# Four edits to a four-layer graph network kernel: record refill, order of the running sums, messages in PSUM, layout of the last reduction

## The chip, the cores and the metric

The kernel runs on one core of one Trainium2 chip. The metric is the device time of one execution in microseconds; lower is better. The engines are TensorE (PE, with its weight loads as PEld), VectorE (DVE), ScalarE (ACT), GpSimd (POOL) and SyncE (SP), which here only starts transfers. PSUM is the memory that TensorE writes its products to.

## The reference

Node features x (100000 x 16) pass through four residual graph layers over the same 50000 edges. Each layer normalises x, reads the source row of every edge, forms a message, sums messages by destination and adds the result to x.

```
edge_index = jnp.stack([src, dst])
h = relu(layernorm(x));  x = x + L0(h)   # message x[src] * edge_weight * weight; plus self loop, clip
h = relu(layernorm(x));  x = x + L1(h)   # message sum_k t[e,k] * (x[dst] @ W[k]), 16 basis products per edge, summed by src
h = relu(layernorm(x));  x = x + L2(h)   # two edge convolutions of 8 outputs, by dst and by src, plus h @ Wr + bias
h = relu(layernorm(x))                   # L3:
m = silu(einsum('ei,ej,ijh->eh', x_j, edge_attr, W_msg_tp) * norm)
agg = segment_sum(m, ...) @ W_msg_lin * norm
u = silu(einsum('ni,nh,ihk->nk', h, agg, W_upd_tp) * norm) @ W_upd_lin * norm
x = x + h + u
```

## The kernel before

Once at the start the edges are sorted: each of 128 partitions owns 784 nodes, cut into blocks of 14 nodes, and the edge records are scattered by GpSimd into a table of 448 slots x 128 lanes, so that all 128 edges of one slot belong to one block of nodes. Then come four **edge stages** (`l` = 0 to 3 in `edges(l)`, one for each layer), each behind a pass over the nodes (`nodes`), and last the **update stage** (`update`, `step`), which computes u for all nodes.

An edge stage is a loop over 56 **groups** of 8 slots (G = 8), four groups to a turn (RING = 4, buffers `rows0` to `rows3` and `rec0` to `rec3`). For a group g:

- SP loads its record into `rec` (`fetch`, L359) and later writes the group's running sums to DRAM (`keep_run`, L365). Before, record g+4 is fetched behind `keep_run` of group g.
- POOL issues eight indirect transfers that fetch the source rows (`gather`, L452).
- ACT builds the one-hot row selector `at_lo` (`partition_of`: eight Abs at L730, one Relu at L740). It waits first until all sums of group g-2 are done (`summed`). Behind it, in stages 1 to 3, ACT copies the transposed features out of PSUM (L762, or L759 in stage 2) and raises `bandS`. In stage 3 it then waits for DVE's `preact` and computes the SiLU (L772), which writes the message buffer `raw`. ACT goes through all this in program order, so `partition_of` of group g+1 stands behind the SiLU of group g.
- PE transposes the rows (L577), waits for `bandS`, computes `product` 0 and 1 (L550), then the first half of `sums` of group g-1 (L541, slots 0 to 3), then `product` 2 and 3 if the stage has four parts (stages 1 and 2), in stage 2 the root products (L566), then the second half of `sums` of g-1. `product` m waits for `used`: DVE must have read product m-2. One fp32 matmul of the source is two instructions in the trace where it multiplies (L541, L550, L642, L619), so a half of `sums` is eight of them.
- DVE forms the messages of group g in `raw`, multiplies them out into `spread` (`spread_out`, L1085), and keeps the running sums of group g-1 (`run`, L1103): eight dependent steps, each acc(t) = acc(t-1) * keep + psK(t). Steps 0 to 3 wait for the first half of `sums`, steps 4 to 7 for the second.

The sums of group g-1 need `spread` of g-1 and the running sums of g-2, since psK holds one group only.

In the update stage 28 quads of nodes make a chunk, and there are seven chunks. For each quad PE makes a product of 1024 columns (L642, four instructions), DVE multiplies it by h into `wide` (L1237), POOL adds its two halves into `halves` (L485), and DVE reduces the result three quads later (`halved`, L1229). `psQ` holds two quads. Three times in a chunk PE turns or multiplies other data in between (L607, L613, L619).

The program has no scheduler: each engine's order is the order of the source, and semaphores with counts hold it together.

Of the kernel before, what the change touches and what calls it, by code (L numbers as in the profile page):

```python
# [4 lines left out]
P = 128  # L5
# [67 lines left out]
def build_gnn(nc, x_in, src_in, dst_in, attr2_in, attr8_in, attr8_rev_in, ew_in, w0_in, slw_in, w1_in,  # L73
# [10 lines left out]
    with ctx:  # L84
# [28 lines left out]
        raw = [sb(f"raw{p}", [P, G * D]) for p in range(2)]  # L113
# [91 lines left out]
        psR = psX[:, 1536:2048]  # L205
        psQ = [psX[:, 0:1024], psX[:, 1024:2048]]
# [23 lines left out]
        pool_go = sem("pool_go")  # L230
        dve_step = sem("dve_step")
# [74 lines left out]
        def _(sp):  # L306
# [4 lines left out]
            with nc.allow_non_contiguous_dma(reason="the last column of edges and small weights"):  # L311
# [42 lines left out]
                for l in range(4):  # L354
# [21 lines left out]
                    with sp.Fori(0, ROUNDS - 1) as i:  # L376
# [3 lines left out]
                    for k in range(RING):  # L380
                        keep_run(k, (ROUNDS - 1) * RING + k)
# [18 lines left out]
        def _(pool):  # L400
# [74 lines left out]
            def update(c, first):  # L475
                xs = x[:, bass.ds(c * CW, CW)]
                for q in range(QUADS):
# [7 lines left out]
                    nc.gpsimd.tensor_tensor(hf, w[:, :, 0:8, :], w[:, :, 8:16, :], ALU.add).then_inc(up["half"], 1)  # L485
# [6 lines left out]
        def _(pe):  # L492
# [23 lines left out]
            for l in range(4):  # L516
# [138 lines left out]
        def _(act):  # L655
# [64 lines left out]
            def edges(l):  # L720
# [25 lines left out]
                def group(i, k, started=True):  # L746
# [23 lines left out]
                    if l == 3:  # L770
                        act.wait_ge(e["preact"], g1)
                        S.activation(raw[k % 2][:, :], basis, ACT.Silu, scale=NORM_MSG).then_inc(e["silu"], 1)  # L772
# [88 lines left out]
        def _(dve):  # L861
# [211 lines left out]
            STEPS = [2, 3, 3, 1]  # L1073

            def edges(l):
# [7 lines left out]
                def spread_out(k):  # L1083
                    par = k % 2
                    V.tensor_tensor(spread[par].rearrange("p (u c f) -> p u c f", c=BC, f=D),  # L1085
                                    v3(at_hi[par][:, :], BC)[:, :, :, None].to_broadcast([P, G, BC, D]),
                                    v3(raw[par][:, :])[:, :, None, :].to_broadcast([P, G, BC, D]), ALU.mult)\
                        .then_inc(e["spread"], 1)

                def run(i, k, first=False, second=False):  # L1090
# [3 lines left out]
                    for t in range(G):  # L1094
                        if t % 4 == 0:
                            dve.wait_ge(e["summed"], q * G + (t + 4))
# [190 lines left out]
```

## Time and profile before

| quantity | value |
|---|---|
| median of 3 runs | 4702.17 us (4700.77 to 4705.04) |
| the profiled execution, its own time | 4702.34 us |
| span of its trace | 4700.4 us |
| busy: PE / PEld / DVE / ACT / POOL | 2180.3 / 1457.8 / 2959.4 / 1172.5 / 3116.2 us |
| TensorE clock granted over the span | 0.706 of full |
| moved by transfers | 319.82 MB |

The span runs from the first to the last instruction of one execution. Busy time is the sum over an engine's instructions. A released wait is shown as the idle time ahead of an instruction and what ended it. Since the stages run one behind the other and have different limits, each is read by itself.

### The profile page before, as it was taken

What the parts mean: (1) busy time and instruction counts of PE and PEld (TensorE: products, weight loads), DVE (VectorE), ACT (ScalarE), POOL (GpSimd) and SP (SyncE); (2) the same over time, 40 slices, a digit from 0 to 9 for tenths busy, and PEclk for the clock granted to TensorE, in tenths of its full rate; (3) what the DMA queues carried; (4) which work ended last, traced back from release to release, by engine and by line L of the source; (5) the groups of instructions that cost most, each with busy time, mean ns of one, the idle gap of its engine ahead of it and who ended that gap; (6) DMA issues with size and microseconds to landing.
All of it is one profiled execution on the core that took longest, in us unless ns stands there. A gap on an engine that the chain in (4) does not pass through costs nothing.

```text
span 4700.4 us, 36042 instructions
## 1 busy us (share of the span) xinstructions
PE 2180.3 (46%) x6770; PEld 1457.8 (31%) x6770; DVE 2959.4 (63%) x4329; ACT 1172.5 (25%) x2942; POOL 3116.2 (66%) x2799
## 2 busy tenths in 40 slices
PE   1100024445400003666666046666632666668998
PEld 0100014444400001343443035555531444443443
DVE  8890025555552003878778867777766777777998
ACT  1010023333410002333333234444422333330110
POOL 4887777777787777666665046666623777764776
PEclk7555566676655556777777567788765888878999
DMA  5010013333431001222222322222233333331110
GB/s 163 7 53 16 8 44 91 91 92 99 95 88 32 5 5 32 71 79 71 79 79 70 97 67 85 82 82 82 82 95 95 97 89 97 94 89 32 31 31 24
DMA packets 200401, 319.82 MB, mean 68 GB/s; under 512 B 83898, under 2 KB 166698, under 8 KB 199971
## 3 DMA queue, kind: packets, MB, share of 16 engines
q1 hardware_dynamic: 112848, 265.61, 16.1%
q0 software_dynamic: 82368, 21.64, 6.0%
q10 hardware_dynamic: 5140, 32.09, 1.8%
q14 instruction: 33, 0.27, 0.0%
q8 instruction: 12, 0.20, 0.0%
HBM read 66.90 MB, written 252.21 MB: 68 GB/s over the span
## 4 chain that ended last, share of the span: by engine, by line
PE 25%; issue 10%; ACT 9%; POOL 8%; DVE 5%; DMA 2%; SPq 2%; DVEq 0%; POOLq 0%; ACTq 0%
PE psX L550 12%; PE psK L541 11%; ACT work L730 6%; POOL rows L452 4%; POOL work L485 4%; DVE work L1103 1%; DMA rows<-table,rec 1%; ACT hats L736 1%; ACT natD L759 1%; ACT work L740 1%; DMA rec<-edges_by_src 1%; PE psX L566 1%; DVE natS L1237 1%; SPq L395 1%; SPq L396 1%
## 5 line engine op out<-in xcount | busy, mean ns | idle before, releaser
L452 POOL DMA_INDIRECT rows<-table,rec x1792 | 1967.5, 1098 | 1077.6 <-issue 528.0
L541 PE MATMUL psK<-work 128*128 128x224 f32 x3584 | 980.3, 436 | 703.8 <-DVE work L1085 361.3
L541 PEld LDWEIGHTS psK<-work 128*128 128x128 f32 x3584 | 877.9, 249 | 919.9 <-issue 500.5
L730 ACT ACTIVATE work<-iota,rec 128x128 f32<-128x128 f32 x1792 | 547.7, 388 | 2038.4 <-PE psK L541 1382.1
L1103 DVE SCALAR_TENSOR_TENSOR work<-work,keep,psK 128x224 f32<-128x224 f32 x1792 | 799.8, 446 | 236.6 <-DVE work L1103 42.4
L550 PE MATMUL psX<-natD 128*128 128x512 f32 (+1 forms) x1120 | 707.9, 775 | 505.0 <-ACT natD L762 285.1
L434 POOL DMA_INDIRECT edges_by_dst<-natD,pos x391 | 440.3, 1126 | 184.9 <-issue 126.7
L550 PEld LDWEIGHTS psX<-natD 128*128 128x128 f32 x1120 | 287.8, 274 | 714.1 <-issue 658.3
L434 POOL DMA_INDIRECT edges_by_src<-natS,pos x391 | 407.3, 1042 | 127.3 <-issue 127.3
L1085 DVE TENSOR_TENSOR work<-at_hi,raw 128x1792 f32<-128x1792 f32 x224 | 453.5, 2024 | 6.2 <-ACT raw L772 0.4
L577 PE MATMUL psX<-ident,rows 128*128 128x128 f32 x168 | 52.6, 313 | 848.2 <-DMA rows<-table,rec 848.2
L642 PE MATMUL psX<-natD,work 128*128 128x512 f32 x784 | 377.6, 613 | 11.4 <-ACT work L808 1.0
L485 POOL TENSOR_TENSOR work<-natS 128x512 f32<-128x512 f32 x196 | 248.0, 1274 | 173.9 <-DVE natS L1237 173.9
L1112 DVE TENSOR_TENSOR raw<-rows,rec 128x128 f32<-128x128 f32 x56 | 16.4, 292 | 531.8 <-DMA rows<-table,rec 531.8
L577 PEld LDWEIGHTS psX<-ident,rows 128*128 128x128 f32 x168 | 24.6, 146 | 873.1 <-issue 534.0
L1237 DVE TENSOR_TENSOR natS<-psX,h 128x1024 f32<-128x1024 f32 x196 | 241.7, 1233 | 43.1 <-PE psX L642 43.1
L740 ACT ACTIVATE work<-work,one 128x1024 f32<-128x1024 f32 x224 | 256.4, 1144 | 5.4
L1121 DVE TENSOR_TENSOR natD<-hats 128x128 f32<-128x128 f32 x56 | 16.1, 287 | 373.2 <-ACT hats L743 372.4
L1128 DVE TENSOR_TENSOR natD<-psX,natD 128x512 f32<-128x512 f32 x224 | 150.1, 689 | 108.9 <-PE psX L550 101.7
L642 PEld LDWEIGHTS psX<-natD,work 128*128 128x128 f32 x784 | 136.1, 190 | 239.4 <-DVE natS L1237 131.2
L1229 DVE TENSOR_REDUCE work<-work 128x64 f32<-128x512 f32 x196 | 202.5, 1035 | 0.0
L1141 DVE TENSOR_TENSOR natD<-psX,rec 128x288 f32<-128x288 f32 x224 | 97.1, 452 | 144.9 <-PE psX L550 143.3
(142 smaller groups left out, 1881.1 us busy)
## 6 DMA issues: line engine op xcount, KB each, us to landing
scan<-work SPq DMA_DIRECT2D x224, 896.0 KB, 3.8
rows<-table,rec POOLq DMA_INDIRECT x1792
table<-h ACTq DMA_DIRECT2D x28, 896.0 KB, 3.6
work<-scan SPq DMA_DIRECT2D x168, 112.0 KB, 2.0
rec<-edges_by_dst SPq DMA_DIRECT2D x112, 84.0 KB
natD<-scan SPq DMA_DIRECT2D x56, 112.0 KB, 2.0
edges_by_dst<-natD,pos POOLq DMA_INDIRECT x391, 2.1
edges_by_src<-natS,pos POOLq DMA_INDIRECT x391
```

The costliest lines, as they stand in the source:

```text
L434: pool.indirect_dma_start(out=rec_by[s].ap(), out_offset=bass.IndirectOffsetOnAxis(ap=pos[s][0:n, u:u + 1], axis=0), in_=nat[0:n, u * F:(u ...
L452: pool.indirect_dma_start(out=rows[k][:, u * D:(u + 1) * D], out_offset=None, in_=table.ap(), in_offset=bass.IndirectOffsetOnAxis(ap=rec[k ...
L485: nc.gpsimd.tensor_tensor(hf, w[:, :, 0:8, :], w[:, :, 8:16, :], ALU.add).then_inc(up["half"], 1)
L541: nc.tensor.matmul(psK[:, o:o + BW], at_lo[par][:, t * P:(t + 1) * P], spread[par][:, t * BW:(t + 1) * BW], start=True, stop=True)\
L550: nc.tensor.matmul(psP[m % 2][:, 0:w.shape[1]], featT[:, s * P:(s + 1) * P], w, start=True, stop=True).then_inc(e["prod"], 1)
L642: k = nc.tensor.matmul(psQ[q % 2][:, j * 512:(j + 1) * 512], rt[:, b * P:(b + 1) * P], W4[:, m * 512:(m + 1) * 512], start=True, stop=True)
L730: a = S.activation(at_lo[par][:, t * P:(t + 1) * P], iota1[:, :], ACT.Abs, bias=field(l, k, LO[ORDER[l]])[:, t, :])
L740: S.activation(at_lo[par], at_lo[par], ACT.Relu, scale=-1.0, bias=one[:, :]).then_inc(e["lo"], 1)
L1085: V.tensor_tensor(spread[par].rearrange("p (u c f) -> p u c f", c=BC, f=D), v3(at_hi[par][:, :], BC)[:, :, :, None].to_broadcast([P, G, BC ...
L1103: V.scalar_tensor_tensor(acc[par][:, t * BW:(t + 1) * BW], was, keep[s][:, bass.ds(q * G + t, 1)], psK[:, o:o + BW], ALU.mult, ALU.add).th ...
L1229: k = V.tensor_reduce(v3(tD[:, 64 * q:64 * q + 64]), products(q)[1].rearrange("p u i k -> p u k i"), AX.X, ALU.add)
L1237: V.tensor_tensor(v3(wide[q % DEEP]), v3(psQ[q % 2]), bc(h[:, bass.ds(c * CW + 64 * q, 64)]), ALU.mult).then_inc(up["used"], 1)
```

## The change

1. **Records.** SP's `again` refills `rec[k]` with record g+4 as soon as DVE has finished `spread` of group g and ACT its selector; `keep_run` of group g-1 stands behind it.
2. **Running sums.** The eight steps of `run` for group g-1 are no longer one block. They are put between the operations that form and spread the messages of group g. `spread_out` is cut into two halves of 896 elements, and each half of `sums` waits for its own half. In stage 1 the reduction is cut into two halves as well. In stage 2 DVE waits for the root products before it writes `raw`.
3. **Messages in PSUM.** `raw` lies in psR (PSUM) instead of SBUF.
4. **Last stage.** `W4` is written with its inner two axes swapped, so that `wide` and `halves` are [u, k, i] instead of [u, i, k]. DVE's reduction then runs over neighbours; POOL's addition reads runs of 8 elements.

PE's and ACT's orders stay as they are, except for PE's waits.

DVE in the loop of stage 3, one group, before; L1080 is the first operation of the group, L1154 reads products 0 and 1, L1159 is the reduction ahead of the SiLU, and L1103 at the end is step 0 of the running sums:

```order
L1080 TENSOR_TENSOR at_hi1<-iota14,rec1 128x112 [waits rec1]
L1153 ISA
L1154 TENSOR_TENSOR natD<-psX,rec1 128x512 [waits e3_prod]
L1153 REGISTER_ALU
L1154 TENSOR_TENSOR natD<-psX,rec1 128x512 [waits e3_prod]
L1159 TENSOR_REDUCE natD<-natD 128x128 [waits e3_used]
L1096 ISA
L1098 REGISTER_ALU [waits e3_summed]
L1103 ISA [waits e3_run,out0]
L1103 SCALAR_TENSOR_TENSOR work<-work,keep1,psK 128x224
```

The same place in the changed kernel, where the lines are L1092, L1188 and L1114:

```order
L1092 TENSOR_TENSOR at_hi1<-iota14,rec1 128x112 [waits rec1]
L1107 ISA
L1109 REGISTER_ALU [waits e3_summed]
L1114 ISA [waits e3_run,out0]
L1114 SCALAR_TENSOR_TENSOR work<-work,keep1,psK 128x224
L1187 ISA
L1188 TENSOR_TENSOR natD<-psX,rec1 128x512 [waits e3_prod]
L1111 REGISTER_ALU
L1114 ISA [waits e3_run]
L1114 SCALAR_TENSOR_TENSOR work<-work,keep1,psK 128x224
L1187 REGISTER_ALU
L1188 TENSOR_TENSOR natD<-psX,rec1 128x512 [waits e3_prod]
```

The wait for `summed` now stands ahead of both operations on the products instead of behind them and their reduction.

DVE in the loop of stage 1, around the four operations on the products (L1128), before:

```order
L1121 TENSOR_TENSOR natD<-hats0 128x128 [waits e1_hats]
L1080 TENSOR_TENSOR at_hi0<-iota14,rec2 128x112 [waits rec2]
L70 REGISTER_ALU
L1127 ISA [waits dve_step]
L1128 TENSOR_TENSOR natD<-psX,natD 128x512 [waits e1_prod]
L1127 REGISTER_ALU
L1128 TENSOR_TENSOR natD<-psX,natD 128x512 [waits e1_prod]
L1127 REGISTER_ALU
L1128 TENSOR_TENSOR natD<-psX,natD 128x512 [waits e1_prod]
```

and in the changed kernel, where they are L1153 and the steps of the running sums L1114:

```order
L1146 TENSOR_TENSOR natD<-hats0 128x128 [waits e1_hats]
L1092 TENSOR_TENSOR at_hi0<-iota14,rec2 128x112 [waits rec2]
L70 REGISTER_ALU
L1152 ISA [waits dve_step]
L1153 TENSOR_TENSOR natD<-psX,natD 128x512 [waits e1_prod]
L1107 ISA
L1114 ISA [waits e1_run,out1,e1_summed]
L1114 SCALAR_TENSOR_TENSOR work<-work,keep1,psK 128x224
L1152 REGISTER_ALU
L1153 TENSOR_TENSOR natD<-psX,natD 128x512 [waits e1_prod]
```

The second operation on the products now stands behind step 0 of the running sums, which waits for the first half of `sums`. Stage 2 has the same form.

The core of the diff:

```diff
-        raw = [sb(f"raw{p}", [P, G * D]) for p in range(2)]
+        raw = [psR[:, 256 + i * P:256 + (i + 1) * P] for i in range(2)]
...
-            return (wide[q % DEEP].rearrange("p (u i k) -> p u i k", i=D, k=D),
-                    halves[q % DEEP].rearrange("p (u i k) -> p u i k", i=D // 2, k=D))
+            return (wide[q % DEEP].rearrange("p (u k i) -> p u k i", k=D, i=D),
+                    halves[q % DEEP].rearrange("p (u k i) -> p u k i", k=D, i=D // 2))
...
+                    def again(k, g):
+
+                        sp.wait_ge(e["spread"], 2 * g + 2)
+                        sp.sem_inc(sp_go, 1)
+                        sp.wait_ge(e["lo"], g + 1)
+                        fetch(k, g + RING)
...
                         for k in range(RING):
-                            keep_run(k, i * RING + k)
-                            fetch(k, i * RING + (RING + k))
+                            again(k, i * RING + (RING + k))
+                            keep_run((k - 1) % RING, i * RING + (RING + k - 1))
...
+                    pe.wait_ge(e["spread"], 2 * q + (half + 1))
                     if half == 0:
-                        pe.wait_ge(e["spread"], q + 1)
                         pe.wait_ge(e["lo"], q + 1)
...
                     if l == 0:
                         dve.wait_ge(gath[k], i * GATHERED + (PAST_GATHERED[l] + GATHERED))
-                        V.tensor_tensor(v3(raw[par][:, :]), v3(rows[k][:, :]),
+                        V.tensor_tensor(out3, v3(rows[k][:, :]),
                                         field(l, k, D_EW).to_broadcast([P, G, D]), ALU.mult).then_inc(e["taken"], 1)
+                        r(0)
                         columns(i, k)
+                        r(1)
...
                     else:
                         columns(i, k)
+                        r(0)
                         for m in range(2):
...
+                            r(1 + m)
                         dve.wait_ge(e["used"], g * 2 + 2)
                         V.tensor_reduce(v3(basis), prod[:, 0:1024].rearrange("p (u h j) -> p u h j", h=D, j=T2),
                                         AX.X, ALU.add).then_inc(e["preact"], 1)
...
+                        r(3)
+                        r(4)
+                        r(5)
+                        dve.wait_ge(e["silu"], g + 1)
                     own.settle()
-                    spread_out(k)
-                    if l != 3 and not first:
-                        run(i, k, second, third)
+                    spread_out(k, 0)
+                    r(6)
+                    spread_out(k, 1)
+                    r(7)
```

`r(t)` is step t of `run` for group g-1.

## Rows read from the trace of the kernel before

**Rows 1.** `spread_out` by edge stage 0 to 3: durations min/median/max in ns, first and last start.
```profile
L1085 DVE TENSOR_TENSOR work<-at_hi,raw x56: 2024/2025/2096, 644.1 to 1277.7; 128x1792 f32<-128x1792 f32 x56
L1085 DVE TENSOR_TENSOR work<-at_hi,raw x56: 2024/2024/2027, 1831.6 to 2580.8; 128x1792 f32<-128x1792 f32 x56
L1085 DVE TENSOR_TENSOR work<-at_hi,raw x56: 2024/2025/2074, 2760.3 to 3465.0; 128x1792 f32<-128x1792 f32 x56
L1085 DVE TENSOR_TENSOR work<-at_hi,raw x56: 2015/2018/2049, 3608.2 to 4223.3; 128x1792 f32<-128x1792 f32 x56
```

**Rows 2.** Windows: stretch, length, busy PE, PEld, DVE, ACT, POOL; PEclk, DMA share, GB/s.
```profile
644.00:1278.00 634.00, 303.41 (x880) 258.87 (x880) 337.71 (x654) 200.68 (x509) 499.00 (x444) 0.69 0.33 91
3608.00:4223.00 615.00, 401.61 (x1155) 261.65 (x1155) 453.31 (x715) 225.45 (x606) 468.11 (x434) 0.81 0.32 91
```

**Rows 3.** Stage 0: gathers (min/median/max ns); timeline: start, us, engine, [idle before].
```profile
L452 POOL DMA_INDIRECT rows<-table,rec x1792: 938/944/2797, 632.2 to 4207.1; - x200
...
899.94 2.02 DVE L1085 TENSOR_TENSOR work<-at_hi,raw 128x1792 f32<-128x1792 f32 x1
900.20 2.58 POOL L452 DMA_INDIRECT rows<-table,rec  x1 [0.30 <-issue]
```

**Rows 4.** Timeline of one group of stage 1.
```profile
2210.70 2.44 ACT L730 ACTIVATE work<-iota,rec 128x128 f32<-128x128 f32 x8 [9.02 <-PE psK L541]
2215.52 3.78 PE L550 MATMUL psX<-natD 128*128 128x512 f32 x4 [4.81 <-ACT natD L762]
2219.20 1.29 DVE L1128 TENSOR_TENSOR natD<-psX,natD 128x512 f32<-128x512 f32 x2
2220.89 1.88 PE L550 MATMUL psX<-natD 128*128 128x512 f32 x4
2222.61 1.68 PE L541 MATMUL psK<-work 128*128 128x224 f32 x8
```

**Rows 5.** Timeline of one group of stage 2.
```profile
3113.75 0.82 DVE L1141 TENSOR_TENSOR natD<-psX,rec 128x288 f32<-128x288 f32 x2
3114.93 1.13 PE L550 MATMUL psX<-natD 128*128 128x288 f32 x4
```

**Rows 6.** Timeline of stage 3: one group, and PE's start and DVE's step 0 of another.
```profile
3904.75 0.31 ACT L772 ACTIVATE raw<-natD 128x128 f32<-128x128 f32 x1 [5.76 <-DVE natD L1159]
3905.80 2.44 ACT L730 ACTIVATE work<-iota,rec 128x128 f32<-128x128 f32 x8 [0.74 <-PE psK L541]
3908.27 1.15 ACT L740 ACTIVATE work<-work,one 128x1024 f32<-128x1024 f32 x1
3910.54 0.28 ACT L762 ACTIVATE natD<-psX 128x128 f32<-128x128 f32 x1 [1.12 <-PE psX L577]
3910.95 3.78 PE L550 MATMUL psX<-natD 128*128 128x512 f32 x4 [0.44 <-ACT natD L762]
3915.49 1.22 DVE L1159 TENSOR_REDUCE natD<-natD 128x128 f32<-128x1024 f32 x1
3917.29 1.03 DVE L1103 SCALAR_TENSOR_TENSOR work<-work,keep,psK 128x224 f32<-128x224 f32 x2 [0.58 <-PE psK L541]
...
4055.24 3.02 PE L550 MATMUL psX<-natD 128*128 128x512 f32 x4 [0.74 <-ACT natD L762]
4060.72 0.45 DVE L1103 SCALAR_TENSOR_TENSOR work<-work,keep,psK 128x224 f32<-128x224 f32 x1 [0.47 <-PE psK L541]
```

**Rows 7.** Update stage: lines L1237, L485 (min/median/max ns, first and last start); timeline.
```profile
L1237 DVE TENSOR_TENSOR natS<-psX,h x196: 1209/1228/1334, 4257.8 to 4678.0; 128x1024 f32<-128x1024 f32 x196
L485 POOL TENSOR_TENSOR work<-natS x196: 1257/1274/1294, 4259.1 to 4679.3; 128x512 f32<-128x512 f32 x196
4391.96 3.29 PE L619 MATMUL psK<-natD,work 128*128 128x128 f32 x28
```

**Rows 8.** Groups by shape: busy us, mean ns, idle before.
```profile
L1229 DVE TENSOR_REDUCE work<-work 128x64 f32<-128x512 f32 x196 | 202.5, 1035 | 0.0
L1147 DVE TENSOR_REDUCE raw<-natD 128x64 f32<-128x576 f32 x112 | 79.1, 748 | 1.9
```

More of the change, by code:

```diff
@@ L230, in build_gnn @@
         pool_go = sem("pool_go")
+        sp_go = sem("sp_go")
         dve_step = sem("dve_step")
@@ L1081, in columns, with spread_out @@
                                             field(l, k, HI[s]).to_broadcast([P, G, BC]), ALU.is_equal))
[L1083 to L1087, printed above, removed]
+                def spread_out(k, half):
+                    par, u = k % 2, slice(4 * half, 4 * half + 4)
+                    V.tensor_tensor(spread[par].rearrange("p (u c f) -> p u c f", c=BC, f=D)[:, u],
+                                    v3(at_hi[par][:, :], BC)[:, u, :, None].to_broadcast([P, 4, BC, D]),
+                                    v3(raw[par])[:, u, None, :].to_broadcast([P, 4, BC, D]), ALU.mult)\
@@ L1107, in messages @@
-                def messages(i, k):
+                    if t % 4 == 0:
+                        dve.wait_ge(e["summed"], q * G + (t + 4))
+                    if t == 0 and not first and not second:
+                        dve.wait_ge(run_out[par], i * 32 + (PAST_OUT[l] + 16 * ((k - 1) // 2)))
+                    if t or not first:
+                        dve.wait_ge(e["run"], q * G + t)
+                    o = t // 2 * 512 + t % 2 * BW
+                    was = acc[par][:, (t - 1) * BW:t * BW] if t else acc[1 - par][:, (G - 1) * BW:G * BW]
@@ L1108, in messages, with group, r @@
+                    V.scalar_tensor_tensor(acc[par][:, t * BW:(t + 1) * BW], was,
+                                           keep[s][:, bass.ds(q * G + t, 1)], psK[:, o:o + BW],
+                                           ALU.mult, ALU.add).then_inc(e["run"], 1)
+                def group(i, k, first=False, second=False, third=False):
+                    own.begin(i, STEPS[l] * RING)
+                    own.k = STEPS[l] * k
                     g = i * RING + k
                     par = k % 2
+                    out3 = v3(raw[par])
+                    def r(t):
+                        if not first:
+                            run(i, k, t, second, third)
@@ L1131, in messages @@
                                             ALU.mult).then_inc(e["used"], 1)
-                        dve.wait_ge(e["used"], g * 4 + 4)
-                        own.did(V.tensor_reduce(v3(raw[par][:, :]), prod.rearrange("p (u o k) -> p u o k", o=D, k=D),
-                                                AX.X, ALU.add))
+                            r(m)
+                        for half in range(2):
+                            dve.wait_ge(e["used"], g * 4 + (2 * half + 2))
+                            own.did(V.tensor_reduce(out3[:, 4 * half:4 * half + 4, :],
+                                                    prod[:, half * 1024:(half + 1) * 1024]
+                                                    .rearrange("p (u o k) -> p u o k", o=D, k=D), AX.X, ALU.add))
+                            r(4 + half)
                     elif l == 2:
@@ L1160, in messages @@
                                         AX.X, ALU.add).then_inc(e["preact"], 1)
[L1162 to L1169 removed]
+                        r(3)
+                        r(4)
+                        r(5)
+                        dve.wait_ge(e["silu"], g + 1)
                     own.settle()
[L1171 to L1173 removed]
+                    spread_out(k, 0)
+                    r(6)
+                    spread_out(k, 1)
+                    r(7)
                     if l == 2:
@@ L1192, in edges @@
                 own.end(ROUNDS)
-                run(ROUNDS, 0)
+                for t in range(G):
+                    run(ROUNDS, 0, t)
             dve.wait_ge(masks, MASKS)
```

59 lines of the change are left out of this document (23 added, 36 removed).

## The prediction

> **What bounds the kernel now.** I read the stages first, since shares over the whole span mix them. The first and last start of `spread_out` in each edge stage [rows 1] are 55 groups apart, so a group takes 633.6 / 55 = 11.52 us in stage 0, 749.2 / 55 = 13.62 in stage 1, 704.7 / 55 = 12.81 in stage 2 and 615.1 / 55 = 11.18 in stage 3. In the update stage 195 quads take 420.2 us [rows 7], 2.155 us each, or 60.3 us for a chunk of 28. The windows then give busy time by stage: in stage 0 POOL is busy for 499 of 634 us, PE for 303 and DVE for 338 [rows 2].
>
> Then the timeline of one group in each stage, and in it who waits last.
>
> *Stage 0* is POOL's. A gather takes 0.944 us and 0.30 of issue, but one in eight takes 2.58, and it begins inside the 2.02 us of `spread_out` on DVE [rows 3]. Seven times 1.25 and one of 2.88 make 11.6 us, the period.
>
> *Stage 1* is a loop of ACT and PE. ACT begins the selector at 2210.70, released by PE's sums, PE begins the products at 2215.52, released by ACT, and the second pair of products at 2220.89 and the second half of the sums at 2222.61 follow without a gap [rows 4]. The sums' end, 1.68 us on, releases ACT again: 4.82 + 5.37 + 1.72 + 1.7 = 13.6, the period. Neither DVE nor POOL is in it. *Stage 2* has the same loop; its second pair of products begins as the first half of the sums ends [rows 5].
>
> *Stage 3* has two limits of about its period: the gathers, and the same loop of ACT and PE. ACT's selector waited for PE's sums, the copy behind it for the gather and its transpose [rows 6]. DVE's chain is not late there: it reads the products, reduces, and hands over to the SiLU; step 0 of the running sums, behind all this, waits for PE [rows 6].
>
> **The change part by part.**
>
> *Messages in PSUM.* `spread_out` reads `at_hi` and `raw`, today both in SBUF, and the gather that falls on it is stretched by 1.64 us [rows 3]. The running sums have one input in SBUF and one in PSUM, and gathers beside them stay at the median. With `raw` in PSUM, I take it that the stretch goes in all stages. It pays where POOL is the limit. Stage 0: 8 x 1.25 = 9.98 us instead of 11.52, times 55 = **-85 us**. What is next there: DVE has some 6.5 to 7.5 us of work in a group and PE 303 / 56 = 5.4 [rows 2], both under 9.98. If the stretch stays, the term is 0; more than the median of a gather can't be won.
>
> The Trainium skill, page SBUF — State Buffer, section SBUF: two separate sides, has this as a lock: a DVE instruction with two SBUF inputs and a GpSimd instruction that reads SBUF hold a shared port one at a time. The stretched gather agrees with it (2.58 against 0.944 us [rows 3]). By that page L1112 and L1080, with both inputs still in SBUF, would go on locking for their short time.
>
> *Records.* The refill moves ahead of the write of the running sums. POOL isn't held by records in stage 0 and has gathers ready ahead of PE in the others; cover is the three groups in flight. On SP the write of g-1 stands behind the fetch, one issue later. I price it at nothing, between -0.1 and +0.1 us a group.
>
> *Running sums, stages 1 and 2.* Cutting the block saves DVE time (eight steps of 0.45 us no longer wait for one another), which no one waits for. But it moves a wait. Step 0 waits for the first half of PE's sums, and the second DVE operation on the products stands behind it; product 3 on PE waits for that operation (`used`). Today product 3 follows product 2 at half of the pair's time. Call T the end of the first half of the sums. Stage 1: product 2 begins at T - 0.17 and product 3 would begin at T + 0.7. In the changed kernel step 0 takes 0.45, the operation 0.69 less an overlap of 0.05 (two take 1.29 [rows 4]), and signals cost 0.1: T + 1.27. PE waits **0.57 us** in each group, on the loop that sets the period; times 55 = **+31 us**. Stage 2: product 3 begins now at T + 0.4 (half of 1.13 [rows 5] from T - 0.16), afterwards at T + 0.1 + 0.45 + 0.45 = T + 1.02: 0.62, **+34 us**. Both ends: 0 if step 0 can start before the eighth matmul is through, and 1.0 us a group if each signal costs more, so 0 to +55 for each stage. The half `spread` and its earlier release bring nothing here, because PE comes to the sums later than that.
>
> *Running sums, stage 3.* This is the largest term. DVE's new order is selector, step 0, product operation, step 1, product operation, step 2, reduction, then SiLU on ACT. Step 0 of group g-1's sums waits for PE, which does those sums behind both products of g. Those wait for ACT's copy, which stands behind the selector, which stands behind the SiLU of g-1. So a loop is closed that wasn't there: SiLU, selector, copy, products, first half of the sums, step 0, product operations, reduction, SiLU. Its length from rows:
> - SiLU to the start of the selector 0.25 (0.31 long, less overlap); selector from 3905.80 to 3909.42 is 3.62; copy to the start of the products 0.41, less 0.1 of overlap: 0.25 + 3.9 [rows 6].
> - Start of the products to the start of a step 0 that waited for PE: 3917.29 - 3910.95 = 6.34, and 4060.72 - 4055.24 = 5.48 [rows 6]. I take 6.2, nearer the first, because PE will have idled longer before.
> - Step 0 to the SiLU: three steps of 0.45, two operations of 0.69 [as in rows 4], a reduction of 1.22, less five overlaps: 3.75.
>
> Sum 14.1 us against 11.18: 2.92 x 55 = **+161 us**. All that makes it vary is PE's speed: 5.48 gives 13.4 (+122), and 6.7, if the whole stretch ran like the four products, 14.6 (+188). The relieved POOL (9.98) no longer sets anything here; its gain is lost.
>
> *Last stage.* The reduction over neighbours: L1147 takes 748 ns for 576 elements in runs of nine, L1229 1035 for 512 elements 16 apart [rows 8]. So it falls to about 0.69 us, 0.345 less in each quad. DVE's cycle was 1.23 + 1.035 less overlap, 2.07; it becomes 1.72. PE is then level with it: four matmuls take 1.72 [rows 4] at full clock, and three times a chunk it does other work, 3.1 us for L619 [rows 7] and about 1.7 for each of the two transposes. PE's floor is 28 x 1.72 + 6.5 = 54.7 us a chunk, and with two buffers DVE and PE can't make up for each other: 56.5. From 60.3 that is 3.8 x 7 = **-27 us**; ends -39 (PE's floor) and 0. POOL's addition in runs of 8 elements has no row. I take its 1.274 us [rows 7] as unchanged; the bound above is the factor between DVE's strided and unstrided reduction, 1.5.
>
> The Trainium skill, page GPSIMD Engine Reference, section Performance pitfalls for Q7 kernels, prices strided reads of GpSimd at half as much again from a step over 8 bytes between elements. The inner step here stays one element, so by that rule POOL's time stays; no row of this trace shows a strided read on POOL.
>
> **The sum.** The profiled execution took 4702.3 us, of which 4700.4 are span; its time is the median of the runs but for 0.2 us. 4702.3 - 85 + 31 + 34 + 161 - 27 = **4816 us**, 2.4% slower.
>
> **Rivals.**
> - *The clock.* The granted clock in stage 3 is 0.81 [rows 2], and after each idle time four products take 3.78 us where they take 1.88 at 2.4 GHz [rows 4, 6]. Were PE at 2.4 GHz from the start, products and half sums would need 1.72 + 1.6 = 3.3 instead of 6.2, and the loop 11.2: no loss in stage 3, **4655 us**, faster by 1%. Against it: PE's idle time before the products grows from some 5 us to over 6, and the clock was low behind the shorter one. This is the case on the other side of no change. It decides at a loop of 12.0 us, where the total is 4702.
> - *The stretch stays*, because it depends on something other than the place of `raw`. Then stage 0 keeps 11.52: **4901 us**. For it: one gather shows it only beside one kind of instruction. Against: gathers beside the sums, with a PSUM input, are not stretched.
> - *POOL's addition slows* to 1.9 us. A chunk then needs 28 x 2.0 + 2 x 4 = 64 us on POOL, 7.5 more than forecast: **4868 us**.
> - *Half of the loop.* The step that I called late could be covered: PE's first half of the sums could end earlier if the copy's release comes sooner than I read, with a loop near 12.7. Then 4739 us.
>
> **How the numbers follow.** Forecast 0.60, the clock 0.12, half of the loop 0.12, POOL's addition 0.09, the stretch 0.07. The forecast's own range is 4770 to 4860 (clock in stage 3 and the ends of stages 1 and 2). With half of the loop and POOL's addition it is 4690 to 4875. About 0.2% is what a measurement of this kernel can tell from no change, here 9 us. Faster: the clock and a part of the half loop, 0.16; same 0.04; slower 0.80.
>
> **What would show it.** Stage 0 at 10.0 us a group, no gather over 1.2 us beside `spread_out`. In stage 3 a step 0 (L1114) that waits for PE in each group, ACT waiting for DVE's reduction for longer than now, and no wait for gathers. In stages 1 and 2 product 3 a gap behind product 2. L1229's successor at 0.69 us. The forecast is wrong if stage 3 stays below 12 us a group.

## The result, and where the time went

The changed kernel takes 4779.57 us (median of 8 runs, 4777.74 to 4784.09), the kernel before 4701.99 (4695.95 to 4705.69): a ratio of 1.0166, 95% interval 1.0155 to 1.0177. It is slower. The forecast was 4816 us.

The profile page of the changed kernel begins with its span and the busy time of each engine, and gives the granted TensorE clock in 40 slices (PEclk, in tenths of full speed):

```profile
span 4777.5 us, 37418 instructions
...
PE 2155.6 (45%) x6770; PEld 1448.0 (30%) x6770; DVE 2766.0 (58%) x4609; ACT 1166.0 (24%) x2942; POOL 2835.5 (59%) x2799
...
PEclk7555567777555568888886577777757777777999
```

Every engine is busy for less time than before, POOL by 281 us and DVE by 193, and the span is 77 us longer. Busy time says nothing of the loops between engines; the stages do.

The starts of `spread_out` by stage (L1097, two halves for each group), with min/median/max in ns, answer to [rows 1]; L1268 answers to the first line of [rows 7]:

```profile
L1097 DVE TENSOR_TENSOR work<-at_hi,psX x112: 1077/1080/1086, 642.5 to 1206.2; 128x896 f32<-128x896 f32 x112
L1097 DVE TENSOR_TENSOR work<-at_hi,psX x112: 1075/1080/1087, 1751.3 to 2535.5; 128x896 f32<-128x896 f32 x112
...
L1268 DVE TENSOR_TENSOR natS<-psX,h x196: 1210/1215/1226, 4382.4 to 4756.1; 128x1024 f32<-128x1024 f32 x196
```

The last start is that of a second half; the first half stands 1.4 us earlier. Counted from first half to first half over 55 groups, and for the update stage over 195 quads:

| stage | before, us a group | after | forecast | difference over the stage |
|---|---|---|---|---|
| 0 | 11.52 | 10.22 | 9.98 | -80 (to the start of stage 1) |
| 1 | 13.62 | 14.23 | 14.19 | +34 |
| 2 | 12.81 | 13.60 | 13.43 | +43 |
| 3 | 11.18 | 13.66 | 14.1 | +136 |
| update, us a quad | 2.155 | 1.916 | 2.02 | -46 |

The passes over the nodes between the stages and the tail make up the other -9 us; the sum is the 77 us between the spans. Stage 0 is counted by what moves the next stage: GpSimd starts on the second sort when its gathers are out, and stage 1 begins 80.3 us earlier (1751.3 instead of 1831.6). The gathers themselves show the same: from the first to the last of their 448 it is 559.2 us (630.6 to 1189.8) instead of 639.1 (632.2 to 1271.3).

The windows by stage (columns as in [rows 2]) show the clock; the first is stage 1 of the kernel before, the others are the changed kernel's edge stages:

```profile
1831.00:2581.00 750.00, 491.62 (x1375) 304.07 (x1375) 595.92 (x874) 253.36 (x811) 484.21 (x432) 0.75 0.26 75
...
643.00:1205.00 562.00, 291.47 (x880) 250.02 (x880) 326.70 (x714) 207.35 (x532) 425.04 (x449) 0.72 0.39 103
1752.00:2534.00 782.00, 495.87 (x1374) 295.78 (x1374) 552.44 (x988) 253.06 (x810) 405.74 (x431) 0.84 0.23 72
2712.00:3459.00 747.00, 488.52 (x1855) 396.68 (x1855) 484.12 (x1042) 294.56 (x760) 406.73 (x431) 0.78 0.25 77
3597.00:4348.00 751.00, 403.99 (x1155) 267.90 (x1155) 418.89 (x769) 218.31 (x604) 408.69 (x434) 0.75 0.24 75
```

In stage 1 the granted clock rose, from 0.75 to 0.84, and the stage is longer even so. In stage 3 it fell from 0.81 [rows 2] to 0.75; DVE is busy for 419 of 751 us and POOL for 409: neither is the bound there. Why the stage is longer shows in its timeline, one group (start, us, engine, idle time and releaser in brackets):

```profile
3709.02 3.78 PE L562 MATMUL psX<-natD 128*128 128x512 f32 x4 [6.32 <-ACT natD L774]
3709.08 0.27 DVE L1092 TENSOR_TENSOR at_hi<-iota,rec 128x112 f32<-128x112 f32 x1
3712.59 3.63 PE L553 MATMUL psK<-work 128*128 128x224 f32 x16
3715.00 0.45 DVE L1114 SCALAR_TENSOR_TENSOR work<-work,keep,psK 128x224 f32<-128x224 f32 x1 [5.65 <-PE psK L553]
3715.36 0.68 DVE L1188 TENSOR_TENSOR natD<-psX,rec 128x512 f32<-128x512 f32 x1
3717.28 1.21 DVE L1194 TENSOR_REDUCE natD<-natD 128x128 f32<-128x1024 f32 x1
3718.52 0.28 ACT L784 ACTIVATE psX<-natD 128x128 f32<-128x128 f32 x1 [9.63 <-DVE natD L1194]
3718.74 2.43 ACT L742 ACTIVATE work<-iota,rec 128x128 f32<-128x128 f32 x8
3722.64 3.77 PE L562 MATMUL psX<-natD 128*128 128x512 f32 x4 [6.31 <-ACT natD L774]
```

DVE has its selector at 3709.35 and then stands for 5.65 us until PE has done the first half of the sums, ahead of both operations on products of which the first was ready long before. ACT waits 9.63 us for the reduction where it waited 5.76 [rows 6], and starts the selector of the next group right behind the SiLU, with no wait for PE's sums left. PE waits 6.31 us for ACT's copy. From one start of PE's products to the next it is 13.62 us.

The waits of the whole kernel, summed (us in total, times, longest), have two lines near the top that say the same:

```profile
DVE work L1114 <- PE psK L553: 715.3, 229, 7.0
...
ACT psX L784 <- DVE natD L1194: 532.6, 56, 9.9
```

Of the 715.3 us, 308.4 (54 waits) lie in stage 3. Before, the step of the running sums waited for PE 22.6 us in 30 cases in the whole kernel, and the SiLU for the reduction 314.2 us in 56.

Stage 1, the first half of the sums and what follows it:

```profile
2211.98 1.68 PE L553 MATMUL psK<-work 128*128 128x224 f32 x8
2213.49 1.02 PE L562 MATMUL psX<-natD 128*128 128x512 f32 x2
2213.95 0.45 DVE L1114 SCALAR_TENSOR_TENSOR work<-work,keep,psK 128x224 f32<-128x224 f32 x1 [2.38 <-PE psK L553]
2214.31 0.68 DVE L1153 TENSOR_TENSOR natD<-psX,natD 128x512 f32<-128x512 f32 x1
2215.05 1.12 PE L562 MATMUL psX<-natD 128*128 128x512 f32 x2 [0.54 <-DVE natD L1153]
```

The second pair of products, one run of four at 1.88 us in [rows 4], is now torn in two: PE waits 0.54 us for DVE's second operation, which stands behind step 0. This wait comes in each of the 55 groups, 27 us in stage 1 and 30 in stage 2.

### The profile page after: what moved, and what is told of

Read it like the earlier page. It is cut to its first block, busy times and chain, and to the rows that moved or that the text cites. A ratio compares the mean times of both kernels' runs of the same rounds, so it can differ in the third digit from the quotient of the medians.

```text
span 4777.5 us, 37418 instructions
## 1 busy us (share of the span) xinstructions
PE 2155.6 (45%) x6770; PEld 1448.0 (30%) x6770; DVE 2766.0 (58%) x4609; ACT 1166.0 (24%) x2942; POOL 2835.5 (59%) x2799
## 4 chain that ended last, share of the span: by engine, by line
PE 26%; ACT 12%; issue 10%; DVE 7%; POOL 5%; SPq 2%; DMA 1%; DVEq 1%; ACTq 0%; POOLq 0%
PE psX L562 13%; PE psK L553 12%; ACT work L742 8%; POOL work L497 4%; ACT work L752 2%; DVE natD L1194 1%; DVE work L1114 1%; ACT hats L748 1%; ACT natD L771 1%; PE psX L578 1%; POOL rows L464 1%; DVE natD L1153 1%; SPq L407 1%; SPq L408 1%; PE psX L654 1%
## 5 line engine op out<-in xcount | busy, mean ns | idle before, releaser
L464 POOL DMA_INDIRECT rows<-table,rec x1792 | 1692.2, 944 | 1454.4 <-issue 527.4
L1114 DVE SCALAR_TENSOR_TENSOR work<-work,keep,psK 128x224 f32<-128x224 f32 x1792 | 792.3, 442 | 760.9 <-PE psK L553 715.3
L562 PE MATMUL psX<-natD 128*128 128x512 f32 (+1 forms) x1120 | 734.2, 781 | 881.0 <-ACT natD L774 596.1
L562 PEld LDWEIGHTS psX<-natD 128*128 128x128 f32 x1120 | 276.8, 272 | 1137.8 <-issue 955.5
L1097 DVE TENSOR_TENSOR work<-at_hi,psX 128x896 f32<-128x896 f32 x448 | 483.4, 1080 | 0.6 <-ACT psX L784 0.3
L654 PE MATMUL psX<-natD,work 128*128 128x512 f32 x784 | 343.1, 597 | 1.1 <-ACT work L820 1.0
L1132 DVE TENSOR_TENSOR psX<-rows,rec 128x128 f32<-128x128 f32 x56 | 17.2, 306 | 494.9 <-DMA rows<-table,rec 494.9
L1268 DVE TENSOR_TENSOR natS<-psX,h 128x1024 f32<-128x1024 f32 x196 | 238.3, 1216 | 61.8 <-PE psX L654 61.4
L1153 DVE TENSOR_TENSOR natD<-psX,natD 128x512 f32<-128x512 f32 x224 | 153.7, 686 | 82.9 <-PE psX L562 82.8
L784 ACT ACTIVATE psX<-natD 128x128 f32<-128x128 f32 x56 | 15.8, 281 | 532.6 <-DVE natD L1194 532.6
L685 ACT ACTIVATE work<-h 128x1792 f32<-128x1792 f32 x28 | 47.5, 1697 | 399.2 <-DVE h L1003 399.2
```

The costliest lines, as they stand in the source:

```text
L464: pool.indirect_dma_start(out=rows[k][:, u * D:(u + 1) * D], out_offset=None, in_=table.ap(), in_offset=bass.IndirectOffsetOnAxis(ap=rec[k ...
L562: nc.tensor.matmul(psP[m % 2][:, 0:w.shape[1]], featT[:, s * P:(s + 1) * P], w, start=True, stop=True).then_inc(e["prod"], 1)
L654: k = nc.tensor.matmul(psQ[q % 2][:, j * 512:(j + 1) * 512], rt[:, b * P:(b + 1) * P], W4[:, m * 512:(m + 1) * 512], start=True, stop=True)
L1114: V.scalar_tensor_tensor(acc[par][:, t * BW:(t + 1) * BW], was, keep[s][:, bass.ds(q * G + t, 1)], psK[:, o:o + BW], ALU.mult, ALU.add).th ...
L1153: V.tensor_tensor(prod[:, m * 512:(m + 1) * 512].rearrange("p (u o k) -> p u o k", o=D, k=D), psP[m % 2].rearrange("p (u o k) -> p u o k", ...
L1268: V.tensor_tensor(products(q)[0], psQ[q % 2].rearrange("p (u k i) -> p u k i", k=D, i=D), v3(h[:, bass.ds(c * CW + 64 * q, 64)])[:, :, Non ...
```

## The experiments

Eleven kernels were run, in three sets, each set beside the kernel before. Where no profile row is shown, times by stage are taken from the same lines as above. "Changed kernel" is the kernel of the diff.

### Stage 3: the steps back behind the reduction

```diff
                     else:
                         columns(i, k)
-                        r(0)
                         for m in range(2):
...
-                            r(1 + m)
...
-                        r(3)
-                        r(4)
-                        r(5)
+                        for t in range(6):
+                            r(t)
                         dve.wait_ge(e["silu"], g + 1)
```

> The changed kernel, with one edit in stage 3: steps 0 to 5 of the running sums stand behind the reduction that feeds the SiLU, as before the change; all else stays changed. My theory: the loop SiLU, selector, copy, products, first half of the sums, step 0, reduction is open again, and a group of stage 3 takes 10.6 to 11.2 us instead of 13.66, so 135 to 168 us less: 4612 to 4645 us in all. Rival (stage 3 lost its time to the cut spread, to the message buffer in PSUM, or to a lower TensorE clock by itself): stage 3 stays at 13 us or more, 4740 to 4780 us.

Measured: 4621.95 us, 0.9825 of the kernel before (0.9809 to 0.9842). Stage 3 takes 10.85 us a group, all other stages are as in the changed kernel. Its group, to be read beside the one above:

```profile
3801.59 3.38 PE L562 MATMUL psX<-natD 128*128 128x512 f32 x4 [3.85 <-ACT natD L774]
3805.72 1.22 DVE L1192 TENSOR_REDUCE natD<-natD 128x128 f32<-128x1024 f32 x1
3806.98 0.28 ACT L784 ACTIVATE psX<-natD 128x128 f32<-128x128 f32 x1 [5.52 <-DVE natD L1192]
3808.09 2.45 ACT L742 ACTIVATE work<-iota,rec 128x128 f32<-128x128 f32 x8 [0.83 <-PE psK L553]
3812.01 3.77 PE L562 MATMUL psX<-natD 128*128 128x512 f32 x4 [3.91 <-ACT natD L774]
```

The SiLU comes 5.4 us behind the start of the products instead of 9.5, and the selector waits for PE's sums again (0.83), as it did before the change. So the order of DVE's operations alone is worth 154 us in this stage (13.66 to 10.85 over 55 groups), more than the 136 that the change lost there; the cut spread and the buffer in PSUM, which are still in this kernel, cost stage 3 nothing.

### Stages 1 and 2: step 0 one place later

```diff
                         for m in range(4):
...
-                            r(m)
+                            if m:
+                                r(m - 1)
+                        r(3)
```

> The changed kernel, with one edit in stages 1 and 2: step 0 of the running sums stands behind the second operation on the products, steps 1 to 3 follow by one place each. My theory: product 3 on TensorE no longer waits for VectorE, stage 1 goes from 14.23 back to 13.6 us a group and stage 2 from 13.60 to 12.8, 78 us less: about 4702 us. Rival (stages 1 and 2 grew through the order of the transfers or through the wait for the root products): no change in them, 4780 us.

Measured: 4703.98 us, 0.9995 (0.9986 to 1.0005). Stage 1 takes 13.65 us a group and stage 2 12.77, stage 3 13.68. The second pair of products of stage 1 is whole again:

```profile
2206.25 0.69 DVE L1153 TENSOR_TENSOR natD<-psX,natD 128x512 f32<-128x512 f32 x1 [1.02 <-PE psX L562]
2207.82 1.88 PE L562 MATMUL psX<-natD 128*128 128x512 f32 x4
2208.12 0.45 DVE L1114 SCALAR_TENSOR_TENSOR work<-work,keep,psK 128x224 f32<-128x224 f32 x1 [1.18 <-PE psK L553]
```

All that stage 2 had lost (0.79 us a group, against 0.62 forecast) comes back with this edit, though the wait for the root products and the order of the transfers stay. They cost nothing that shows. Of the 43 us of stage 2 the torn pair's own wait is 30; where the other 13 lie I haven't read from the rows, only that the same edit gives them back.

### Both

> The changed kernel with both edits of the first two runs of this set. The stages run one behind the other, so the two gains should add: 4780 less 150 less 78, 4552 us (4535 to 4570). If the gains share a cause, less than their sum.

Measured: 4544.65 us, 0.9663 (0.9647 to 0.9679). The two edits alone gave 157.6 us (stage 3) and 75.6 (stages 1 and 2), 233 of the 235 that this kernel is faster than the changed one. The gains add. With two of its orders repaired the change is worth 3.4%.

### The message buffer back in SBUF

```diff
+        raw = [sb(f"raw{p}", [P, G * D])[:, :] for p in range(2)]
...
-        raw = [psR[:, 256 + i * P:256 + (i + 1) * P] for i in range(2)]
```

> The changed kernel with the message buffer back in SBUF, all else changed. My theory: the gather beside a half of the spread is stretched again; stage 0 goes from 10.0 to 11.3 to 11.8 us a group (each half is 1.08 us long and may stretch one gather), 75 to 100 us more; the other stages, where GpSimd is not the limit, stay: 4855 to 4880 us. Rival (stage 0 gained by the earlier refill or by the new order of the steps): stage 0 stays at 10.0, 4780 us.

Measured: 4800.81 us, 1.0204 (1.0187 to 1.0221) of the kernel before, 21 us more than the changed kernel instead of 75 to 100. Stage 0 takes 10.61 us a group. Both theories missed. Stretched gathers are there again, but shorter: the longest is 1.87 us where it was 2.80 [rows 3].

```profile
L464 POOL DMA_INDIRECT rows<-table,rec x1792: 938/945/1868, 631.3 to 4328.7; - x200
```

So the place of the buffer was only one of two causes of the gain in stage 0. The next two runs take each by itself, from the kernel before.

### The kernel before with the buffer in PSUM

```diff
-        raw = [sb(f"raw{p}", [P, G * D]) for p in range(2)]
...
+        raw = [psR[:, 256 + i * P:256 + (i + 1) * P] for i in range(2)]
...
                         dve.wait_ge(e["used"], g * 4 + 4)
+                        dve.wait_ge(root_s["sums"], g + 1)
                         for side in range(2):
```

> The kernel before with one edit: the message buffer lies in PSUM (with the wait for the root products that this needs in stage 2). The spread is one operation of 1792 elements. My theory, the place of the buffer: no gather is stretched, stage 0 takes 10.0 to 10.3 us a group instead of 11.52, stage 3 some 10.8 instead of 11.18, the rest as before: 4705 less 80 less 20, about 4605 us. Rival, which the last set brought up (cutting the spread took the stretch away, since with the buffer back in SBUF stage 0 rose by only 0.4 us a group): stage 0 stays at 11.5 and the total at 4700.

Measured: 4611.4 us, 0.9804 (0.9788 to 0.982), stage 0 at 10.19, stage 3 at 10.98.

```profile
L1085 DVE TENSOR_TENSOR work<-at_hi,psX x56: 2020/2021/2022, 644.1 to 1204.7; 128x1792 f32<-128x1792 f32 x56
```

The spread is as long as before (2.02 us), and not one gather of the kernel is over 1.2 us.

### The kernel before with the spread cut

```diff
-                    V.tensor_tensor(spread[par].rearrange(...), at_hi..., raw..., ALU.mult)\
-                        .then_inc(e["spread"], 1)
+                    for half in range(2):
+                        u = slice(4 * half, 4 * half + 4)
+                        a = V.tensor_tensor(spread[par].rearrange(...)[:, u], at_hi...[:, u], raw...[:, u], ALU.mult)
+                    a.then_inc(e["spread"], 1)
```

> The kernel before with one edit: the spread is two operations of 896 elements, one right behind the other, the message buffer stays in SBUF. If a gather is held up only until the VectorE operation that is running ends, the stretch falls to below 1.1 us and stage 0 to 10.6 to 11.1 us a group: 4655 to 4685 us, and the cut alone explains most of the gain of stage 0. If it needs both operations to be over, stage 0 stays at 11.5 to 11.6 and the total at 4705 to 4715 us (the cut itself costs 0.15 us of VectorE, which no limit sees).

Measured: 4634.87 us, 0.9857 (0.9841 to 0.9874), stage 0 at 10.60. Two places of its stage 0:

```profile
904.64 2.09 DVE L1087 TENSOR_TENSOR work<-at_hi,raw 128x896 f32<-128x896 f32 x2
905.34 1.21 POOL L452 DMA_INDIRECT rows<-table,rec  x1 [0.30 <-issue]
...
916.47 2.09 DVE L1087 TENSOR_TENSOR work<-at_hi,raw 128x896 f32<-128x896 f32 x2
916.84 1.54 POOL L452 DMA_INDIRECT rows<-table,rec  x1 [0.30 <-issue]
```

The two halves follow each other without a gap, from 904.64 to 906.73 and from 916.47 to 918.56, and yet the gathers are held up by only 0.27 and 0.60 us: they end at 906.55 and 918.38, before the second half does. All other places show the same. In the kernel before, all 214 gathers of over 1.2 us end 0.81 to 0.82 us after the spread in which they began; here all 189 do so after the half in which they began. A gather is held up until that one VectorE instruction ends, and the next, which follows at once, doesn't hold it up again, nor is it held up itself: the two halves take 2.09 us with the gather beside them. So either edit gets most of the gain of stage 0 (0.92 us a group for the cut, 1.33 for PSUM), and beside the cut, PSUM is worth 0.4.

### SyncE's old order

```diff
-                            again(k, i * RING + (RING + k))
-                            keep_run((k - 1) % RING, i * RING + (RING + k - 1))
...
+                            keep_run(k, i * RING + k)
+                            fetch(k, i * RING + (RING + k))
```

> The changed kernel with SyncE's old order: the running sums of group g are written first, then record g+4 is fetched. My theory: three groups of records are in flight and no limit of any stage waits for them, so each stage stays within 0.1 us a group and the total at 4780 us (4765 to 4795). Rival (the earlier refill keeps GpSimd's gathers running in stage 0): stage 0 rises above 10.5 us a group, 4800 us or more.

Measured: 4789.82 us, 1.0183 (1.0166 to 1.02), 10 us over the changed kernel. The stages take 10.30, 14.26, 13.63 and 13.64 us a group, within the 0.1 us that was expected, but stage 1 begins at 1758.1 instead of 1751.3: the last gather of stage 0 starts 9.1 us later (1198.9 instead of 1189.8). GpSimd's waits in stage 0 show where: one wait of 9.6 us, ahead of the first gather of the last group. The record of that group is fetched at 1162.48 in the changed kernel, in this run 15 us later:

```profile
1162.48 0.34 SPq L360 DMA_DIRECT2D rec<-edges_by_dst  x1
...
1177.77 0.35 SPq L360 DMA_DIRECT2D rec<-edges_by_dst  x1
1190.16 0.94 POOL L453 DMA_INDIRECT rows<-table,rec  x1 [9.59 <-DVE psX L1121]
```

The view names a DVE operation, but by the semaphores of the trace the record lands at 1189.3, 0.9 us ahead of the gather, and 11.5 us after its issue. Most records of this stage land after 3.5 to 3.7 us; in the window 1178 to 1189 the DMA engines are busy for 0.89 of the time. In the old order a record is issued 10 to 12 us ahead of its gathers, in the new order some 21, and the last group is where 12 isn't enough. So the refill is worth nothing a group, as forecast, and some 9 us once, at the end of stage 0. In the medians that is 0.2%, at the edge of what these runs tell apart: this run's lowest, 4782.08, is within the changed kernel's range, and the two intervals overlap. Against it stand the starts of stage 1: 1746.9 to 1753.6 in the seven traces with the new order of SyncE and `raw` in PSUM, 1758.1 here.

### The kernel before with the last stage's layout

```diff
-            return (wide[q % DEEP].rearrange("p (u i k) -> p u i k", i=D, k=D),
-                    halves[q % DEEP].rearrange("p (u i k) -> p u i k", i=D // 2, k=D))
+            return (wide[q % DEEP].rearrange("p (u k i) -> p u k i", k=D, i=D),
+                    halves[q % DEEP].rearrange("p (u k i) -> p u k i", k=D, i=D // 2))
...
-                    V.tensor_tensor(v3(wide[q % DEEP]), v3(psQ[q % 2]), bc(h[...]),
+                    V.tensor_tensor(products(q)[0], psQ[q % 2].rearrange("p (u k i) -> p u k i", k=D, i=D),
+                                    v3(h[...])[:, :, None, :].to_broadcast([P, 4, D, D]),
```

(with `W4`, POOL's addition and the reduction as in the change)

> The kernel before with the layout of the last stage alone. If the 46.5 us that the update stage lost between the two traces come from this edit, a quad takes 1.916 us instead of 2.155 and the total is 4705 less 47, 4658 us, with the four edge stages as before. The prediction's 27 us would give 4678. If a part came from elsewhere (the lower load on GpSimd), more than 1.92 us a quad.

Measured: 4658.07 us, 0.9907 (0.9891 to 0.9924); a quad takes 1.911 us, the edge stages are as before. The whole gain of the update stage is this edit's.

### Beyond both kernels: the sums ahead of the products

In stages 1 to 3 of the changed kernel PE idles 4 to 6 us for ACT's copy. On top of the two repaired orders, the first half of the sums is put into that time, first in all stages:

```diff
+                    if not first:
+                        sums(i, k, 0, second)
+                    if l:
                         pe.wait_ge(e["bandS"], g + 1)
                         product(i, k, 0, first)
                         product(i, k, 1, first)
-                    if not first:
-                        sums(i, k, 0, second)
```

> The kernel of e3_both with one more edit: TensorE does the first half of the sums of group g-1 ahead of the products of group g, in the time in which it waits for ScalarE. My theory is that stages 1 and 2 are a loop of ScalarE and TensorE: the loop loses one half of the sums, 1.7 to 2.2 us, unless VectorE (about 11 us a group in stage 1) or the clock, which has longer to fall, takes over: stage 1 from 13.66 to 12.0 to 12.8, stage 2 from 12.77 to 11.3 to 12.2, stage 3 from 10.86 to 10.0 to 10.5: 4545 less 100 to 190, about 4400 us. Rival (VectorE is the limit there): no stage changes, 4545 us.

Measured: 4469.61 us, 0.9506 (0.949 to 0.9522). Stage 2 falls from 12.77 to 10.24, more than expected; stage 1 stays at 13.63 and stage 3 rises from 10.86 to 11.98. In stage 1 the sums wait for the spread and end after the copy is ready:

```profile
2212.45 3.35 PE L553 MATMUL psK<-work 128*128 128x224 f32 x8 [4.24 <-DVE work L1098]
2212.57 0.25 ACT L775 ACTIVATE natD<-psX 128x128 f32<-128x128 f32 x1
2215.59 4.65 PE L562 MATMUL psX<-natD 128*128 128x512 f32 x8
```

The clock is granted at 0.50 over these eight sums. In stage 3 the half spread stands behind the SiLU, and the products now behind the sums of that spread: another loop of the kind that the change had closed. Stages 1 and 3 missed the expected 12.0 to 12.8 and 10.0 to 10.5, and the total its 4400.

So the next kernel has the new order on PE in stage 2 alone (`if l == 2 and not first`):

> The kernel of e3_both, with the first half of the sums ahead of the products in stage 2 alone, where it took 2.5 us off a group, and not in stage 3, where it closed another loop (SiLU, spread, sums, products, reduction) and added 1.1. Stages by group 10.3, 13.66, 10.24, 10.86: 4545 less 139, 4406 us.

Measured: 4405.91 us, 0.9367 (0.9351 to 0.9383), stages 10.25, 13.64, 10.25 and 10.86.

The last one has it in stages 1 and 2, and brings in stage 1 each half of the spread right behind its half of the reduction:

```diff
                             own.did(V.tensor_reduce(out3[:, 4 * half:4 * half + 4, :],
...
                             r(4 + half)
+                            own.settle()
+                            spread_out(k, half)
```

> The kernel of e11, and in stage 1 the same order on TensorE, with each half of the spread right behind its half of the reduction. In the run with the sums first in stage 1 (13.63 us a group, no gain) the sums began at the end of the first half of the spread, as the copy that releases the products was ready as well. With the half some 1.7 us earlier the sums should be through when the copy comes: stage 1 at 12.0 to 12.8 us, total 4330 to 4370 us. If VectorE or a lower clock is the limit there, 13.3 us or more and 4390 to 4406.

Measured: 4273.51 us, 0.9086 (0.9071 to 0.9101) of the kernel before. Stage 1 takes 11.19 us a group, below the range that I expected:

```profile
2208.92 1.78 PE L553 MATMUL psK<-work 128*128 128x224 f32 x8 [2.76 <-DVE work L1099]
2210.52 0.25 ACT L776 ACTIVATE natD<-psX 128x128 f32<-128x128 f32 x1
2210.91 1.98 PE L562 MATMUL psX<-natD 128*128 128x512 f32 x4 [0.21 <-ACT natD L776]
```

The sums are through at 2210.70, just as the copy comes. They take 1.78 us where the run with the new order in all stages took 3.35. PE's longest idle time in a group is 2.76 us instead of 4.24 there. The loop is best compared with the run just before this one, whose PE in one group of stage 1 comes first here, then this kernel's:

```profile
2205.02 3.78 PE L562 MATMUL psX<-natD 128*128 128x512 f32 x4 [4.74 <-ACT natD L776]
2208.59 1.99 PE L553 MATMUL psK<-work 128*128 128x224 f32 x8
2210.42 1.88 PE L562 MATMUL psX<-natD 128*128 128x512 f32 x4
2212.13 1.68 PE L553 MATMUL psK<-work 128*128 128x224 f32 x8
...
2200.05 1.98 PE L562 MATMUL psX<-natD 128*128 128x512 f32 x4 [0.28 <-ACT natD L776]
2202.55 1.98 PE L562 MATMUL psX<-natD 128*128 128x512 f32 x4 [0.52 <-DVE natD L1155]
2204.38 1.68 PE L553 MATMUL psK<-work 128*128 128x224 f32 x8
```

From the start of the products to the second half of the sums it was 7.11 us and is 4.33. Of the 2.78 us, 1.83 (2208.59 to 2210.42) are the half of the sums that moved away; the other 0.95 are the first products, twice as fast, less a new wait of 0.52 us for DVE. This is the fastest kernel of the study.

## Why the prediction was right, and where its terms were off

The direction was right, and for its reason. Point by point:

- **Stage 3**, +161 forecast, +136 measured. The closed loop is there link by link, and opening it alone (4622 us) gives the time back. The terms were 4.15 us from the SiLU to the products (4.12 measured), 6.2 from there to step 0 (5.98 and, in the next group, 5.84) and 3.75 from step 0 to the SiLU (3.52: 3715.00 to 3718.52). The mis-sized ones are the last two: steps put between other operations follow at 0.36 us, not at 0.40, and PE was no slower than in the rows before, though the clock in the stage fell to 0.75.
- **Stages 1 and 2**, +31 and +34 forecast, +34 and +43 measured. The torn pair of products is in the trace (27 and 30 us of waits), and moving step 0 by one place gives all back. Under-sized is stage 2, by 9.
- **Stage 0**, -85 forecast, -80 measured at the start of stage 1; the gathers run at 559.2 / 447 = 1.251 us each, 10.0 a group. The step that failed is the reason, not the size: I gave the whole term to the buffer in PSUM and wrote that without it the term is 0. In the changed kernel it is 0.4 us a group of the 1.3; the cut of the spread does the rest, and I had priced the cut at nothing for POOL. So a stretch that stayed would have cost this kernel 21 us and not 85. DVE's work in a group was misread as well, 338 / 56 = 6.0 us by [rows 2] and not 6.5 to 7.5; nothing hung on it.
- **Update stage**, -27 forecast, -46 measured. The reduction fell to 676 ns as read from [rows 8] (0.69), POOL's addition stayed at 1.26 us. What failed is the step from PE's floor of 54.7 us a chunk to 56.5, on the ground that DVE and PE can't make up for each other: PE is busy for 373.4 of the 373.7 us between the first and the last quad, and a whole chunk takes 54.5 us (60.9 before), read between the first and the last of six blocks of L619 in the changed kernel. They can make up for each other. The 60.3 of the forecast was a little low, because only six of the seven sets of other work on PE lie between the first and the last quad.
- **Records**, 0 forecast; undoing them costs some 10 us, nearly all in one wait at the end of stage 0. The step that failed is "cover is the three groups in flight": in the old order that is 10 to 12 us, and one record took 11.5 to land. The kernel before, whose stage 0 was slower and whose last record landed in 5.0 us, had no such wait.
- **The sum.** Too high by 25 in stage 3 and by 19 in the update stage, too low by 12 in stages 1 and 2 and by 5 in stage 0; the passes over the nodes and the tail, at which no term was put, gave another 9: 4816 - 25 - 19 + 12 + 5 - 9 = 4780. That the total is only 36 off is in part luck: 17 us of error one way take from 53 the other way.
- **Rivals.** The clock at 2.4 GHz from the start of the products: it was not, four products take 3.78 us in stage 3, at a granted clock of 0.50. POOL's addition: not slower. Half of the loop: no, all of it.

## What to carry to other kernels

An operation in the middle of an engine's order brings its wait with it: before work is put "between", ask for each operation behind it who waits for that, and follow the answer round; if it comes back to the same wait, a loop has been closed, and its length is the new period whatever the busy times say. Behind the operations that other engines wait for, the same wait cost nothing. And where an idle engine heads the loop, look for work whose inputs are ready by then: half of the sums, moved to there, was worth 2.5 us a group in stage 2, but only where the inputs really were ready.

## What the runs showed of the hardware

A GpSimd gather that begins beside a VectorE operation with two SBUF inputs is held up until that one instruction ends, and an instruction that follows with no gap doesn't hold it up again: 2.58 us beside one spread of 2.02, 1.21 and 1.54 beside two of 1.08 back to back, and in both kernels every gather of over 1.2 us ends 0.81 to 0.82 us after the operation in which it began. With one of the two inputs in PSUM no gather of 1792 was over 1.2 us. The Trainium skill, page SBUF — State Buffer, section SBUF: two separate sides, has the lock as held for the whole instruction; these runs agree with it for the VectorE instruction, in the 0.81 to 0.82 us that the gather has left when it ends. The same section has the lock the other way round as well, a GpSimd instruction holding VectorE up; no row here shows that, the half that follows takes its 1.08 us while the gather runs. I had read the lock from that page and not the consequence that the length of one instruction is what counts. The short operations with two SBUF inputs hold gathers up in the same way: the 16 gathers of over 1.0 us that are left in the changed kernel, the longest 1.064, end 0.80 to 0.82 us after one of them.

The same eight sums ran at the two levels of TensorE's clock in two kernels: after 4.24 us of idle time they took 3.35 us at a granted clock of 0.50 (1.2 GHz), after 2.76 us they took 1.78 us at 1.00 (2.4 GHz). The rows show the order of events, not more; over the whole of stage 1 the granted clock is 0.75 in the first of these kernels and in the run just before the last, and 0.91 in the last. In the group shown the faster products are 0.95 of the 2.78 us gained.
